# Most projections, value tiles, score bounds and modulation rows move from the opening stage into the first attention tile of a transformer block

## The chip, the cores and the metric

One Trainium2 chip, 8 cores, the same program on each, one batch element per core, no traffic between cores. The metric is device time in microseconds of the slowest core. TensorE (PE) multiplies, VectorE (DVE) and ScalarE (ACT) work on whole tiles, GpSimd (POOL) does some element work and issues software-driven DMAs in its own program order, SyncE (SP) issues the rest of the DMAs in its order. Each engine runs its list in order, and waits on semaphores.

## The reference

```python
mod = silu(c) @ wmod                      # (8, 6*1024): sa, ca, ga, sb, cb, gb
ga, gb = sign * max(|g|, 0.25)
h = layernorm(x) * (1 + ca) + sa          # x: (8, 2048, 1024)
q = rope(h @ Wq); k = rope(h @ Wk)        # 32 heads of 32
v = h @ Wv                                # 16 heads of 64
probs = softmax(q k^T / sqrt(32))         # 32 maps of 2048 x 2048
attn = (probs[2n] - lam * probs[2n+1]) @ v, rms-normed per head
x = x + ga * (attn @ Wo)
h = layernorm(x) * (1 + cb) + sb
# BitLinear: activations rounded to int8 by row, weights to {-1, 0, 1} by the mean of |w|
x = x + gb * bitlinear(silu(bitlinear(h, wg)) * bitlinear(h, wu), wd)   # inner size 4096
```

## The kernel before

**Opening stage.** The tokens come in four tiles of 512. `stats`, `moments`, `center1`, `affine` make the normalised and modulated `hch` (bf16, feature-major). `v_tiles` makes 32 value tiles (16 token chunks by two halves), which ACT copies into `v4` and SP stores to DRAM. Between them PE makes eight modulation rows (`mod(4)` to `mod(11)`), each of which needs its own slice of `wmod` in `wmb`. Then come 64 projections (q, then k: 8 feature blocks by 4 token tiles): 8 matmuls on PE, three rotary operations on DVE (lines 1120 to 1122), the sum on POOL (line 580), squares on ACT (line 950), a norm product on PE (line 707), and a store to DRAM by SP. During them ACT also sums the absolute values of the gate and up weights (`load_sum`, line 956). A chain of small operations then gives `mneg`, an upper bound of the scores, which the exponentials subtract, for all 32 maps at once.

**Attention.** 4 query tiles of 512 times 16 head pairs times 8 key blocks are 512 steps. In a step ACT takes two exponentials of 128 x 1024 (lines 966 and 968), and PE makes four score products for the next step, two for each exponential, and sixteen value products for the last one (line 791). Keys, queries and values of a pair come from DRAM (`load_qkv`, on SP, two buffers). At the end of a pair DVE divides (`normalize`, line 1181) before PE may overwrite the sums.

**Filler.** `_schedule` gives each step a list of other PE work, up to a cost of 2.45 in units of about four 512-column matmuls: output projection (O), gate and up (G, U), down (D), transposes. In the first tile (steps 0 to 127) nothing is ready, so that its steps have almost none. When a step's filler costs under 1.5, `scores(s + 1, True, todo)` issues the two score pairs apart, with the filler between them; otherwise all four products go out together, after both exponentials. Filler writes to two PSUM banks (`pv1` and `pm`) in turn, and a bank is free when its reader, mostly DVE, is done (`take`).

**The weight stream.** 68 pieces of 1 MB go through two buffers `wfp` in steps 4, 6, ... 138 (`wstep`): the gate and up weights made ternary straight into SBUF (`wgr`, `wur`), `wo`, the sums of `wd`, then `wd` made ternary and stored to DRAM. POOL issues the load of piece n when DVE has finished piece n - 2 (`load_w`), in its own order. DVE's program is also one list by steps: evacuation of the filler of step s, then the weight piece of step s. So DVE waits in line for a late piece, whatever stands behind it. Each core takes the same path.

Of the kernel before, what the change touches and what calls it, by code (L numbers as in the profile page):

```python
# [10 lines left out]
F32 = mybir.dt.float32  # L11
# [11 lines left out]
NCH = 8  # L23
# [25 lines left out]
def _host_constants():  # L49
    c = {}  # L50
    freq = (1.0 / THETA) ** (2.0 * _IDX / 32.0)
    ang = np.arange(S, dtype=np.float64)[None, :] * freq[:, None]
    c["costab"] = np.cos(ang).astype(np.float32)
    c["sintab"] = (np.sin(ang) * np.where(_EO == 0, 1.0, -1.0)[:, None]).astype(np.float32)
    c["id128f"] = np.eye(128, dtype=np.float32)
    sel = np.zeros((128, 256), np.float32)
    for d in range(8):
        sel[_ROW, 32 * d + 4 * d + _HEAD] = 1.0
    c["seltab"] = sel.astype(BFD)
    c["id128b"] = np.eye(128, dtype=np.float32).astype(BFD)  # L60
    c["id128h"] = np.eye(128, dtype=np.float16)
    return c
# [4 lines left out]
    ("id128f", [128, 128], F32), ("seltab", [128, 256], BF16), ("id128b", [128, 128], BF16),  # L67
# [16 lines left out]
def build_nc():  # L84
# [22 lines left out]

    dr["wdq"] = nc.dram_tensor("wdq", [D, INNER], FP8)
# [14 lines left out]
COST = {"O": 2.0, "G": 1.0, "U": 1.0, "D": 1.0, "AT": 0.3, "XT": 0.2, "PT": 0.2, "WS": 0.2}  # L123
PARTS = {"G": 2, "U": 2, "D": 8}
ROOM = 2.45
LN_GAP = 12


def _schedule():
# [3 lines left out]
    turns, sums = [("AT", dd) for dd in range(NQT * NDUO)], [("WS", 1)]  # L133
# [19 lines left out]
    def due(key):  # L153
# [6 lines left out]
        if kind == "WS":  # L160
            return 107
        if kind == "O":
# [5 lines left out]
            return None if d is None else max(d, 128 * (t // 4 + 1) + O_AFTER)  # L168
# [4 lines left out]
        if kind == "G" and key[2] == 0 and key[3] == 0:  # L173
            return latest((("XT", t, 1), 1))
        if kind == "PT":
            return latest((("U", t, NIB - 1), 3 + key[2] // 3))
        return 0

    s, used = 0, 0.0
    lines = (turns, sums, outs, lead, stream)  # L180
    ready = lambda line: line and due(line[0]) is not None and due(line[0]) <= s
    while any(lines):
        pick = next((line for line in lines if ready(line)), None)
        if pick is None:
            s, used = s + 1, 0.0
            continue
        if used + COST[pick[0][0]] > ROOM or (pick[0][0] in "GUD" and used + COST[pick[0][0]] > 2.45):
            s, used = s + 1, 0.0
            continue
# [3 lines left out]
        done[key[:3]] = s  # L193
# [3 lines left out]
def _emit(nc, dr):  # L197
# [41 lines left out]
    c_sel = at(base, "c_sel", [128, 256], BF16)  # L239
# [17 lines left out]
    nmx = at(base, "nmx", [32, 8], F32)  # L257
    nqk = at(base, "nqk", [32, 2], F32)
    mcol = at(base, "mcol", [32, 1], F32)
    mdiag = at(base, "mdiag", [32, 32], F32)  # L260
# [9 lines left out]
    sp_ = ExitStack()  # L270
    xt = [at(sp_, f"xt{i}", [128, 8 * QT], F32) for i in range(2)]
    hch = [at(sp_, f"h{i}", [128, S], BF16) for i in range(NCH)]
    wA = at(sp_, "wA", [128, 8 * 1024], BF16)
    wB = at(sp_, "wB", [128, 8 * 1024], BF16)
    costab = at(sp_, "s_costab", [128, S], F32)
    sintab = at(sp_, "s_sintab", [128, S], F32)
    wmb = [at(sp_, f"wmb{i}", [128, 8 * 512], BF16) for i in range(2)]
    silb = at(sp_, "silb", [128, 8 * 128], BF16)
    v4 = [at(sp_, f"v4_{i}", [128, 64 * VW], BF16) for i in range(2)]
    t1r = [at(sp_, f"t1r{i}", [128, QT], F32) for i in range(2)]  # L280
    t2r = [at(sp_, f"t2r{i}", [128, QT], F32) for i in range(2)]
    qo = [at(sp_, f"qo{i}", [128, QT], BF16) for i in range(4)]
    sqb = [at(sp_, f"sqb{i}", [128, QT], BF16) for i in range(2)]
    mean1 = [at(sp_, f"mean1_{i}", [128, QT], F32) for i in range(2)]
    rs1 = [at(sp_, f"rs1_{i}", [128, QT], F32) for i in range(2)]
    msq1 = at(sp_, "msq1", [128, QT], F32)
    xb = [at(sp_, f"xb{i}", [128, QT], BF16) for i in range(4)]
    xs = [at(sp_, f"xs{i}", [128, QT], BF16) for i in range(4)]
    sp_.close()


    sa = ExitStack()
    kk = [at(sa, f"kk{i}", [128, 1024], BF16) for i in range(2)]
    vv = [at(sa, f"vv{i}", [128, NKC * VW], BF16) for i in range(2)]
    qq = [at(sa, f"qq{i}", [128, QT], BF16) for i in range(2)]
    eA = [at(sa, f"eA{i}", [128, 1024], BF16) for i in range(2)]
    eB = [at(sa, f"eB{i}", [128, 1024], BF16) for i in range(2)]
    rz = [at(sa, f"rz{i}", [128, 8], F32) for i in range(2)]
    nrm = [at(sa, f"nrm{i}", [128, QT], F32) for i in range(2)]
    dif = [at(sa, f"dif{i}", [128, 256], F32) for i in range(2)]  # L300
    sqd = [at(sa, f"sqd{i}", [128, 256], F32) for i in range(2)]
    ssq = [at(sa, f"ssq{i}", [128, 8], F32) for i in range(2)]
    mt = at(sa, "mt", [128, 8], F32)
    yr = [at(sa, f"yr{i}", [128, 8], F32) for i in range(2)]
    attb = [at(sa, f"attb{i}", [128, QT], BF16) for i in range(2)]
    attnq = [at(sa, f"attnq{i}", [128, QT], BF16) for i in range(NCH)]
    x2 = [at(sa, f"x2_{i}", [128, D], F32) for i in range(NX2)]
    hb = at(sa, "hb", [128, D], F32)
    xq = at(sa, "xq", [128, D], BF16)
    bst = [at(sa, f"bst{i}", [128, 12], F32) for i in range(2)]  # L310
    mv = [at(sa, f"mv{i}", [128, 2], F32) for i in range(NX2)]
    vx = at(sa, "vx", [128, 1], F32)
    rstd = [at(sa, f"rstd{i}", [128, 1], F32) for i in range(NX2)]
    hmx = at(sa, "hmx", [128, 1], F32)
    hinv = at(sa, "hinv", [128, 1], F32)
    hsc = at(sa, "hsc", [128, 1], F32)
    usc = at(sa, "usc", [128, 1], F32)
    gsc = [at(sa, f"gsc{i}", [128, 1], F32) for i in range(2)]
    fac = [at(sa, f"fac{i}", [128, 1], F32) for i in range(2)]
    rmx = [at(sa, f"rmx{i}", [128, NIB], F32) for i in range(2)]  # L320
    pmx = at(sa, "pmx", [128, 1], F32)
    m2c = at(sa, "m2c", [128, 1], F32)
# [12 lines left out]
    sw_.close()
# [1096 lines left out]
```

## Time and profile before

| | |
|---|---|
| median of 3 runs | 2252.96 us (2244.72 to 2328.95) |
| profiled execution | 2251.85 us, span 2250.8 us on core 7 |
| spans of the cores | 2223.3 to 2250.8 us |
| busy on core 7: PE, DVE, ACT, POOL | 1787.7, 1200.9, 1329.0, 386.9 us |
| granted TensorE clock, mean | 0.824 |
| DMA over the span | 280.15 MB, mean 124 GB/s |

Stage boundaries below are the first exponential of a tile: 419.3, 788.5, 1198.4 and 1596.3 us. A busy share of an engine is a mean over a stage; a step of attention cannot be shorter than what each of its engines must do in it.

### The profile page before, as it was taken

The numbers are of one execution on the slowest core, as the hardware profiler recorded it, in microseconds if no ns is written. First come the engines' busy times: TensorE is split into PE (matmuls) and PEld (weight loads), VectorE is DVE, ScalarE is ACT, GpSimd is POOL, SyncE is SP. The second block draws the span as 40 slices with busy tenths as digits, with TensorE's granted clock in tenths as the row PEclk, the third lists the DMA queues.
The fourth block names the chain that finished last, engine by engine and source line by source line (L and its number), as shares of the span: only waits on it lengthen the run. The fifth ranks groups of instructions, "written<-read, shape, count | busy, mean of one in ns | idle before, by whom it ended". The sixth has DMA issues, their size and how long they took to land.

```text
span 2250.8 us, 43160 instructions; the slowest of 8 cores (2223.3 to 2250.8 us)
## 1 busy us (share of the span) xinstructions
PE 1787.7 (79%) x15432; PEld 906.5 (40%) x15432; DVE 1200.9 (53%) x1914; ACT 1329.0 (59%) x1398; POOL 386.9 (17%) x452
## 2 busy tenths in 40 slices
PE   2458588567677668898989888898998889878997
PEld 0123133233344334444444444444444444434443
DVE  4352388477655675555433555544255554436673
ACT  2333356667677656677778766777877677631110
POOL 2132356122222321001101110110110011010000
PEclk8688799555555579899986999998699999869999
DMA  9969988456677761032241043233103223402324
GB/s 199 184 71 144 220 261 261 141 173 216 200 222 234 254 188 57 25 119 71 83 118 37 25 126 88 76 103 118 37 25 118 86 71 117 118 1 71 99 85 140
DMA packets 114934, 280.15 MB, mean 124 GB/s; under 512 B 12840, under 2 KB 49960, under 8 KB 106280
## 3 DMA queue, kind: packets, MB, share of 16 engines
q1 hardware_dynamic: 78840, 149.46, 23.7%
q0 software_dynamic: 35888, 127.93, 21.2%
q8 instruction: 130, 2.13, 0.4%
q14 instruction: 76, 0.62, 0.1%
HBM read 271.00 MB, written 25.23 MB: 132 GB/s over the span
## 4 chain that ended last, share of the span: by engine, by line
PE 45%; DMA 18%; DVE 17%; issue 11%; POOL 4%; ACT 3%; DVEq 1%; SPq 1%; POOLq 0%; ACTq 0%
PE pv L805 7%; PE pm L805 7%; PE pvz L791 7%; DMA wfp<-wd 5%; PE pm L819 5%; PE pb L771 4%; DMA qd<-qo 3%; PE pb L805 3%; DMA wmb<-wmod 2%; DMA kd<-qo 2%; DMA wfp<-wu 2%; ACT eB L968 2%; POOL yr L601 2%; DMA wds<-wdq 2%; PE pv L819 1%
## 5 line engine op out<-in xcount | busy, mean ns | idle before, releaser
L966 ACT ACTIVATE eA<-pb,mneg 128x1024 bf16<-128x1024 f32 x512 | 571.6, 1116 | 398.2 <-PE pb L772 389.6
L968 ACT ACTIVATE eB<-pb,mneg 128x1024 bf16<-128x1024 f32 x512 | 567.9, 1109 | 34.2 <-PE pb L778 34.0
L791 PE MATMUL pvz<-vv,eA 128*128 128x65 bf16 x4096 | 252.8, 214 | 103.9 <-DVE nrm L1181 103.4
L791 PEld LDWEIGHTS pvz<-vv,eA 128*128 128x128 bf16 x4096 | 208.4, 110 | 263.8 <-issue 210.7
L771 PE MATMUL pb<-qq,kk 32*128 32x512 bf16 x512 | 238.4, 466 | 44.7 <-ACT eA L966 12.7
L777 PE MATMUL pb<-qq,kk 32*128 32x512 bf16 x512 | 238.8, 466 | 33.6 <-ACT eB L968 33.2
L791 PE MATMUL pvz<-vv,eB 128*128 128x65 bf16 x4096 | 254.5, 214 | 0.0
L778 PE MATMUL pb<-qq,kk 32*128 32x512 bf16 x512 | 242.4, 473 | 0.0
L772 PE MATMUL pb<-qq,kk 32*128 32x512 bf16 x512 | 242.2, 473 | 0.0
L589 POOL TENSOR_TENSOR dif<-nrm 128x256 f32<-128x256 f32 x64 | 54.4, 849 | 950.5 <-DVE nrm L1181 950.5
L791 PEld LDWEIGHTS pvz<-vv,eB 128*128 128x128 bf16 x4096 | 202.3, 112 | 0.0
L819 PE MATMUL pm<-wds,pT 128*128 128x512 fp8e4 x608 | 157.9, 395 | 6.1 <-DMA wds<-wdq 4.3
L805 PE MATMUL pv<-wur,xq 128*128 128x512 fp8e4 x488 | 121.9, 392 | 7.1 <-DVE pr L1274 6.9
L805 PE MATMUL pm<-wgr,xq 128*128 128x512 fp8e4 x448 | 111.0, 389 | 2.4 <-DVE pr L1274 1.7
L580 POOL TENSOR_TENSOR qo<-t1r,t2r 128x512 bf16<-128x512 f32 x64 | 81.2, 1270 | 95.3 <-DVE t2r L1122 36.4
L950 ACT ACTIVATE sqb<-qo 128x512 bf16<-128x512 bf16 x64 | 40.1, 627 | 96.2 <-POOL qo L580 95.9
L1075 DVE TENSOR_SCALAR wgt<-wfp,hcol 128x2048 bf16<-128x2048 f32 x48 | 63.4, 1320 | 61.0 <-DMA wfp<-wd 26.3
L1285 DVE TENSOR_REDUCE rmx<-pr 128x1 f32<-128x512 f32 x128 | 87.8, 686 | 15.1 <-DVE pr L1281 3.7
L979 ACT ACTIVATE pr<-pb,gsc 128x512 f32<-128x512 f32 x16 | 11.0, 689 | 139.2 <-PE pb L805 139.2
L805 PE MATMUL pv<-wgr,xq 128*128 128x512 fp8e4 x384 | 92.9, 386 | 0.0
L1120 DVE TENSOR_TENSOR t1r<-pb,s_costab 128x512 f32<-128x512 f32 x64 | 44.3, 692 | 87.3 <-PE pb L735 58.3
L1315 DVE TENSOR_SCALAR pT<-pv 128x512 bf16<-128x512 f32 x80 | 55.3, 691 | 66.1 <-PE pv L862 66.1
(232 smaller groups left out, 2799.1 us busy)
## 6 DMA issues: line engine op xcount, KB each, us to landing
wds<-wdq SPq DMA_DIRECT2D x128, 512.0 KB, 4.1
wfp<-wd POOLq DMA_DIRECT2D x32, 1024.0 KB, 7.7
vv<-vd SPq DMA_DIRECT2D x64, 260.0 KB, 3.8
xt<-wg POOLq DMA_DIRECT2D x16, 1024.0 KB, 9.7
xt<-wu POOLq DMA_DIRECT2D x16, 1024.0 KB, 8.4
kk<-kd SPq DMA_DIRECT2D x128, 128.0 KB, 2.8
wfp<-wg POOLq DMA_DIRECT2D x16, 1024.0 KB, 5.9
wfp<-wu POOLq DMA_DIRECT2D x16, 1024.0 KB, 6.6
```

The source lines that it names most:

```text
L580: g.tensor_tensor(qo[m % 4][:], t1r[m % 2][:], t2r[m % 2][:], ALU.add).then_inc(sm("qo_set"), 1)
L771: t.matmul(pb0[:, 0:512], k[0:32, ks], q[0:32, :], start=True, stop=True, tile_position=(0, 0))
L772: t.matmul(pb0[:, 512:1024], k[64:96, ks], q[64:96, :], start=True, stop=True, tile_position=(64, 0)).then_inc(sm("sc_a"), 1)
L777: t.matmul(pb1[:, 0:512], k[32:64, ks], q[32:64, :], start=True, stop=True, tile_position=(32, 0))
L778: t.matmul(pb1[:, 512:1024], k[96:128, ks], q[96:128, :], start=True, stop=True, tile_position=(96, 0)).then_inc(sm("sc_b"), 1)
L791: ins = t.matmul(pvz[:, o:o + VW], e[:, 512 * h + 128 * c:512 * h + 128 * (c + 1)], va, start=(j == 0 and h == 0 and c == 0), stop=(j == 7 ...
L805: ins = t.matmul(b, xq[:, 128 * kc:128 * (kc + 1)], w[:, INNER * kc + 512 * ib:INNER * kc + 512 * (ib + 1)], start=(kc == 0), stop=(kc == 7))
L819: ins = t.matmul(b, pT[c % 2][:, 128 * ic:128 * (ic + 1)], wds[q % NWD][:, 512 * (ic % 8):512 * (ic % 8 + 1)], start=(ic == 0), stop=(ic = ...
L966: s_.activation(eA[s % 2][:], pb0[:], AF.Exp, scale=float(SCAL), bias=mneg[:, 2 * p:2 * p + 1]).then_inc(sm("exp_a"), 1)
L968: s_.activation(eB[s % 2][:], pb1[:], AF.Exp, scale=float(SCAL), bias=mneg[:, 2 * p + 1:2 * p + 2]).then_inc(sm("exp_b"), 1)
L1075: v.tensor_scalar(wgt[:], x[:], hcol[:, w:w + 1], None, ALU.is_gt).then_inc(sm("w_gt"), 1)
L1285: v.reduce_max(rmx[t % 2][:, ib:ib + 1], p[:], axis=AX.X, apply_absolute_value=True).then_inc(sm("p_max"), 1)
```

## The change

What it does:

- 56 of the 64 projections become filler P (steps 0 to 91). Projections are now ordered by pair of head pairs ("duo"): four k tiles, four q tiles. Duo 0 stays in the opening stage, duo d + 1 is made while the pairs of duo d attend. Rotary operations run on DVE in `evacuate`, the sum and now also the square on POOL (`rotate`), the store on SP one step later.
- 16 of the 32 value tiles become filler V (steps 9 to 50), the eight modulation rows filler R (steps 57 to 86, one weight buffer). Norm products and bounds are made by duo (NM, NB), with the square root on POOL (`bound`).
- `PACE` lets 1.9 units of projections into a step. Two PSUM banks as before.
- The two score pairs go out apart in every step before 126 but at a pair's first step.
- The weight stream has 100 pieces, all in attention: 32 sums of the gate and up weights on DVE (steps 2 to 67), those weights made ternary (69 to 134), `wo` (to 142), then `wd`'s sums (147 to 171) and ternary pieces (172 to 196). All ternary pieces go to DRAM; gate and up come back in 16 loads of 0.5 MB (`load_res`, from step 95 on), as SBUF is now laid out in regions that are used again.
- FFN filler starts at step 158 (before 144), down at 206 (before 180). The planner's last step stays 631. `gates` (10 operations on rows of 1024) moves from step 9 to step 116.

```diff
+COST = {..., "P": 1.0, "V": 1.0, "R": 1.0, "NM": 0.9, "NB": 0.1}
+PARTS = {"G": 2, "U": 2, "D": 8, "P": 2, "V": 2, "R": 2}
+NSUM, NWO, NWC = 32, 4, 100
+PACE = 1.9
+FFN_AT = 158
+DOWN_AT = 206
+def wstep(n):
+    return 2 + (21 * n) // 10 if n < 68 else 147 + (8 * (n - 68)) // 5
...
     def wpiece(n):
         if n < 32:
-            return "tern", n
-        if n < 36:
-            return "wo", n - 32
-        return ("sum", n - 4) if n < 52 else ("tern", n - 20)
-
-    def wstep(n):
-        return 4 + 2 * n
+            return "sum", n
+        if n < 64:
+            return "tern", n - 32
+        if n < 68:
+            return "wo", n - 64
+        return ("sum", n - 36) if n < 84 else ("tern", n - 52)
...
+        def load_res(r):
+            if r == 0:
+                y.wait_ge(sm("p_mm"), 64)
+            for i in range(2):
+                y.wait_ge(sm(f"wq_stored{i}"), 16 * (r + 1))
...
+        def rotate(m):
             g.wait_ge(sm("rope_step"), 3 * m + 3)
             if m >= 4:
                 g.wait_ge(sm(f"qk_stored{m % 4}"), 16 * (m // 4))
                 g.wait_ge(sm("sq_set"), m - 3)
             g.tensor_tensor(qo[m % 4][:], t1r[m % 2][:], t2r[m % 2][:], ALU.add).then_inc(sm("qo_set"), 1)
-            if m % 2 and 3 <= m < 59:
-                load_sum((m + 5) // 2)
+            g.wait_ge(sm("qo_set"), m + 1)
+            if m >= 4:
+                g.wait_ge(sm("norm_mm"), m // 4)
+            g.tensor_tensor(sqb[m % 4][:], qo[m % 4][:], qo[m % 4][:], ALU.mult).then_inc(sm("sq_set"), 1)
...
         v_tiles(0, 8)
         stats(2)
-        v_tiles(8, 16)
+        v_tiles(8, 12)
         stats(3)
-        v_tiles(16, 32)
+        v_tiles(12, 16)
...
-        for m in range(64):
+        for m in range(8):
...
-                if sum(COST[k[0]] for k in todo) < 1.5:
+                if (s < 126 or sum(COST[k[0]] for k in todo) < 1.5) and (s + 1) % 8:
                     scores(s + 1, True, todo)
                     continue
                 scores(s + 1)
...
-        s_.activation(sqb[m % 2][:], qo[m % 4][:], AF.Square).then_inc(sm("sq_set"), 1)
...
+            elif kind == "P" and key[2] == 1:
+                rope(key[1])
+            elif kind == "NM":
+                norm_max(key[1])
+            elif kind == "NB":
+                bound_max(key[1])
...
-            if s == 9:
+            if s == 116:
                 gates()
```

## Rows read from the trace of the kernel before

**Rows 1.** The page: span, busy tenths in 40 slices, granted clock, DMA share.

```profile
span 2250.8 us, 43160 instructions; the slowest of 8 cores (2223.3 to 2250.8 us)
...
PE   2458588567677668898989888898998889878997
...
PEclk8688799555555579899986999998699999869999
DMA  9969988456677761032241043233103223402324
```

**Rows 2.** Busy time by stage: window, length, engines' busy us, clock, DMA.

```profile
0.00:206.40 206.40, 98.64 (x498) 40.93 (x499) 73.22 (x97) 68.64 (x113) 50.46 (x49) 0.80 0.86 156
206.40:401.60 195.20, 146.25 (x593) 52.85 (x590) 137.11 (x199) 98.70 (x130) 98.23 (x95) 0.92 0.92 224
...
419.20:788.40 369.20, 265.14 (x2574) 146.53 (x2574) 232.79 (x211) 267.42 (x257) 93.55 (x111) 0.50 0.66 208
788.40:1198.30 409.90, 349.85 (x3522) 186.87 (x3520) 211.87 (x379) 289.76 (x288) 50.85 (x70) 0.87 0.31 92
```

**Rows 3.** The same windows view, first exponential of each step (line 966) alone.

```profile
419.20:788.40 369.20, 142.97 (x129) 0.50 0.66 208
...
736.70:850.20 113.50, 35.73 (x32) 0.61 0.67 212
...
455.80:489.80 34.00, 8.93 (x8) 0.50 0.51 174
```

**Rows 4.** Timeline of PE in the opening stage and at attention's start.

```profile
100.47 3.57 PE L682 MATMUL pm<-wmb,silb 128*128 128x512 bf16 x8 [12.47 <-DMA wmb<-wmod]
...
248.98 0.58 PE L707 MATMUL pvz<-sqb,c_sel 128*32 128x512 bf16 x1 [27.01 <-ACT sqb L950]
...
417.27 0.58 PE L771 MATMUL pb<-qq,kk 32*128 32x512 bf16 x1 [10.88 <-DMA vv<-vd]
```

**Rows 5.** Timeline of ACT in the opening stage.

```profile
74.87 5.77 ACT L908 ACTIVATE h<-xt,modc,capl 128x512 bf16<-128x512 f32 x8 [10.30 <-DVE xt L1042]
...
110.16 4.27 ACT L894 ACTIVATE xs<-xt 128x512 bf16<-128x512 f32 x8
...
128.71 5.76 ACT L908 ACTIVATE h<-xt,modc,capl 128x512 bf16<-128x512 f32 x8 [10.29 <-DVE xt L1042]
...
199.84 0.60 ACT L919 CAST v<-pv 128x512 bf16<-128x512 f32 x1 [1.14 <-PE pv L696]
```

**Rows 6.** Groups of instructions, 206.4 to 401.6 us: busy, mean ns, idle before.

```profile
L580 POOL TENSOR_TENSOR qo<-t1r,t2r 128x512 bf16<-128x512 f32 x64 | 81.2, 1270 | 95.3 <-DVE t2r L1122 36.4 <-DMA qd<-qo 33.9 <-DMA kd<-qo 11.4
...
L1120 DVE TENSOR_TENSOR t1r<-pb,s_costab 128x512 f32<-128x512 f32 x64 | 44.3, 692 | 87.3 <-PE pb L735 58.3 <-POOL qo L580 27.9
```

**Rows 7.** Groups of instructions on DVE, 417 to 800 us.

```profile
L1075 DVE TENSOR_SCALAR wgt<-wfp,hcol 128x2048 bf16<-128x2048 f32 x41 | 54.1, 1320 | 51.9 <-DMA wfp<-wd 21.4 <-DMA wfp<-wu 18.5 <-DMA wfp<-wg 11.6
...
L1071 DVE TENSOR_REDUCE wsp<-wfp 128x1 f32<-128x2048 f32 x16 | 36.6, 2285 | 33.9 <-DMA wfp<-wd 33.9
...
L1084 DVE SCALAR_TENSOR_TENSOR wqn<-wfp,nhcol,wgt 128x2048 fp8e4<-128x2048 f32 x10 | 24.3, 2429 | 1.6 <-DVE wgt L1075 1.4
```

**Rows 8.** Timeline of DVE, first and last of 16 ternary pieces of wd.

```profile
729.60 1.29 DVE L1075 TENSOR_SCALAR wgt<-wfp,hcol 128x2048 bf16<-128x2048 f32 x1 [1.27 <-DMA wfp<-wd]
...
839.43 1.28 DVE L1075 TENSOR_SCALAR wgt<-wfp,hcol 128x2048 bf16<-128x2048 f32 x1
```

**Rows 9.** Timeline of PE in a step with two units of filler.

```profile
1644.13 3.52 PE L805 MATMUL pv<-wgr,xq 128*128 128x512 fp8e4 x8
1647.49 0.41 PE L791 MATMUL pvz<-vv,eA 128*128 128x65 bf16 x8
...
1648.07 0.38 PE L771 MATMUL pb<-qq,kk 32*128 32x512 bf16 x1
...
1648.40 1.90 PE L805 MATMUL pm<-wur,xq 128*128 128x512 fp8e4 x8
```

**Rows 10.** One line's instructions on POOL: min/median/max ns.

```profile
L591 POOL TENSOR_TENSOR sqd<-dif x64: 612/612/2488, 442.3 to 1997.9; 128x256 f32<-128x256 f32 x64
```

More of the change, by code:

```diff
@@ L173, in due @@
         if kind == "G" and key[2] == 0 and key[3] == 0:
-            return latest((("XT", t, 1), 1))
+            d = latest((("XT", t, 1), 1))
+            return d and max(d, FFN_AT)
         if kind == "PT":
             return latest((("U", t, NIB - 1), 3 + key[2] // 3))
-        return 0
-    s, used = 0, 0.0
-    lines = (turns, sums, outs, lead, stream)
+        if kind == "D":
+            return DOWN_AT if t == 0 else 0
+        return 0
+    s, used, credit = 0, 0.0, 2.0
+    lines = (turns, sums, norms, outs, lead, proj, stream)
     ready = lambda line: line and due(line[0]) is not None and due(line[0]) <= s
+    held = lambda line: line is proj and s >= 9 and credit <= 0
     while any(lines):
[L183 to L188, printed above, removed]
+        pick = next((line for line in lines if ready(line) and not held(line)), None)
+        if pick is None or used + COST[pick[0][0]] > ROOM:
+            s, used, credit = s + 1, 0.0, min(credit + PACE, 2.0)
             continue
@@ L279, in _emit @@
[L279 to L286, printed above, removed]
@@ new lines, in _emit, with region @@
+    places = []
+    def region(lo):
+        st = ExitStack()
+        if lo:
+            at(st, f"skip{len(places)}", [128, int(256 * lo)], F32)
+        places.append(st)
+        return st
+    s1 = region(0)
+    xt = [at(s1, f"xt{i}", [128, 8 * QT], F32) for i in range(2)]
+    msq1 = at(s1, "msq1", [128, QT], F32)
+    s1.close()
+    s1 = region(0)
+    kk = [at(s1, f"kk{i}", [128, 1024], BF16) for i in range(2)]
+    vv = [at(s1, f"vv{i}", [128, NKC * VW], BF16) for i in range(2)]
+    qq = [at(s1, f"qq{i}", [128, QT], BF16) for i in range(2)]
@@ L339, in _emit @@
+    x2 = x2a + [at(s5, "x2_4", [128, D], F32)]
+    wds = [at(s5, f"wds{i}", [128, 4096], FP8) for i in range(NWD)]
+    s5.close()
+    pT, wmb = [pT0, pT1], [wmb0, wmb1]
     base.close()
@@ L361, in _emit @@
     bank_of, before = {}, {}
-    last, shut, nth = {}, {}, 0
+    ahead = {("P", m): bankQ[m % 4] for m in range(8)}
+    ahead.update({("NM", 0): pm[:, :], ("NM", 1): pv0, ("NB", 0): pv1[:, :]})
+    last, shut, nth = {0: ("NB", 0), 1: ("NM", 0)}, {}, 0
     for s in range(last_step + 1):
         for k in fill.get(s, []):
-            key = k[:3] if k[0] in PARTS else k
+            key = name(k)
             nth += 1
@@ L642, in pool_program @@
                 inverse_root(s // 16 - 1)
+            for m in range(8, 64):
+                if s == done[("P", m)]:
+                    rotate(m)
+            for d in range(1, NDUO):
+                if s == done[("NB", d)] + 1:
+                    bound(d)
+            for b in range(4, 12):
+                if s == (40 if b == 4 else done[("R", b - 1)] + 1):
+                    load_row(b)
             for t in range(NT):
@@ L936, in act_program @@
         affine(1)
-        v_out(0, 8)
+        for u in range(8):
+            v_out(u)
         squares(2)
@@ L940, in act_program @@
         affine(2)
-        v_out(8, 16)
+        for u in range(8, 12):
+            v_out(u)
         squares(3)
```

589 lines of the change are left out of this document (335 added, 254 removed).

## The prediction

> **What bounds the kernel now.** I read the page's slices first [rows 1]: PE's digits are low in the first seven slices (the opening stage) and 6 to 7 in the first attention tile, while from slice 16 on they are 8 or 9. The granted clock is 5, half of full speed, through the whole first tile. So the first 790 us are where TensorE has room. The windows by stage [rows 2] give it in us: the opening stage takes 419, of which PE is busy for 99 of 206, then 146 of 195 while the projections run. The first tile takes 369.2, PE busy 265 at clock 0.50, ACT 267. The second takes 409.9 with PE busy 350 at 0.87: there PE bounds.
>
> The first tile is bounded by nobody's work. Its 128 steps take 2.88 us each, and ACT's share of a step is 267.4/128 = 2.09 us. The rest is DVE, which stands in line for weight pieces: 52 us of idle time ahead of the ternary operation and 34 ahead of the sum, both ended by DMA [rows 7]. PE then waits for `normalize`. Eight steps took 34.0 us, 4.25 each, where `gates` came on top of pieces [rows 3].
>
> **The opening stage.** Removed from it: 56 projections, 16 value tiles, eight modulation rows. The timelines give the new times:
> - ACT ends its second `affine` at 74.9 + 5.8 = 80.6 [rows 5]. Before, it then copies eight value tiles, and a wait of 12.5 us for a modulation slice lies in between [rows 4]; its third squares start at 110.2. Now only value tiles are left, eight matmuls each at up to 1.9 us [rows 9], two of them ready: six more and a slow start give 13, so 93.6.
> - From third squares to the end of the third `affine` it is 128.7 + 5.8 - 110.2 = 24.3 us. Nothing in it changes: 117.9.
> - Four value copies instead of eight and two rows: about 6.5, so 124.4. The fourth tile the same: 124.4 + 24.3 + 6.5 = 155.2.
> - Eight projections. DVE needs three operations of 0.69 plus gaps, 2.16 each [rows 6]; with the first product ahead that is 19, then the sum on POOL, 1.3: 175.5, and about 1 for the last square.
> - Before, from the end of the projections (401.6) to the first exponential (419.3) it is 17.7, most of it the store and the 10.9 us wait for the first load [rows 4]. The bound's chain is now on POOL; it lies beside that. 176.5 + 18 = 195.
>
> So attention starts at 195 instead of 419: **-224**. The stall of 27 us that the projections met when their stores queued behind weight loads [rows 4] is inside what goes. Uncertain is the first value weight, which now loads beside x: plus or minus 10.
>
> **The first tile, what PE needs.** At full clock eight matmuls take up to 1.9 and start-to-start about 1.74, sixteen value products 0.58 (1647.49 to 1648.07), four score products together 0.33 (to 1648.40) [rows 9]. Issued apart the two pairs cost 0.33 each, which is PE time that the change adds: +0.33 a step. With 1.9 units: 1.65 + 0.58 + 0.66 = 2.89 us. ACT: 2.09 plus 16 value copies and 8 modulation rows of 0.6 [rows 5], under 0.2 us more per step; covered. Score pairs apart let ACT work during the filler, so that PE can be the only bound: lower end 2.89.
>
> **What DVE needs in it.** Until step 69: 42 projections of 2.16 = 91; 32 sums of 2.29 [rows 7] and a gap = 75; normalising and the rest of attention, some 2.5 a pair = 20; norm maxima and bounds, about 9. Sum 195 in 69 steps, 2.83 each. Steps 69 to 92: 14 projections 30, 11 ternary pieces of 1.32 + 2.43 [rows 7] 41, attention 8, bounds 5 = 84 in 23 steps, 3.65 each. So DVE and PE are both full, with two banks between them: the rotary operations of one tile must be over before the next but one can start, one step later. A weight piece of 2.3 to 3.8 us falls in between in every second step, behind whichever stands the next rotary operation. Two nearly full engines with one step of slack do not reach their floor. I take 3.3 for the first 69 (228 us) and 4.1 for the next 23 (94). The ends: 2.89 below; above, 4.25, the step that DVE's queue gave before [rows 3].
>
> **Steps 92 to 128.** No filler; 17 ternary pieces, now with a store to DRAM each. The nearest rows are those of wd, also with stores: from the first to the last of 16 it is 109.8 us, 7.3 a piece, twice the 3.75 of DVE's own work [rows 8]. The ring of two buffers sets that: load, wait, work, then the next load. Gate and up rows are longer and before came in at 5.3 to 5.8 a piece without a store, so I take 6.5: 110 plus 10 for `gates` = 120 (3.3 a step).
>
> First tile: 228 + 94 + 120 = 442 against 369: **+73**.
>
> **Second tile.** FFN filler starts 14 steps later and meets 32 pieces of wd. Steps 128 to 147: 42 + 12 = 54 with little filler. 147 to 172, sums: DVE 2.29/1.56 + 0.35 + 1.5 of FFN work = 3.3, taken as 3.5: 88. 172 to 196: a piece every 1.6 steps at 7.3 us [rows 8] makes 4.4 a step: 106. Ten steps without filler 24. Fifty at 3.15: 158. Sum 430 against 410: **+20**. Third tile: it takes in 15 units that the second could not hold, at 0.87, less what hides: **+7**. The fourth tile and the end have the same plan: 0.
>
> The 16 extra loads of 0.5 MB and 32 stores of 0.25 MB are 16 MB more; they lie in steps 69 to 140, where DMA stood at about 0.66 of its engines' time [rows 2, 3]. Cover gone, 16 MB at 208 GB/s would be 77 us of transfer, of which at most a part stalls.
>
> **Sum:** 2250.8 - 224 + 73 + 20 + 7 = 2127; around the span lies 1 us: 2128. The median of the runs shown is 1 us over the profiled time, no difference.
>
> **Rivals.**
> 1. *All hidden.* DVE waits for pieces in its spare time only, the 92 steps take 2.89 (266), the other 36 three (108): 374, and so 2128 - 68 = 2060. For it: DVE's sum until step 69 is just under PE's. Against: before, with far less on DVE, waits for DMA still reached PE. 0.17.
> 2. *The queue stops all three.* A late piece holds DVE, DVE holds the bank, PE stops, POOL issues the next load late because `rotate` waits before it. 92 steps of 4.25 = 391, and the last 36 at the 3.55 of 736.7 to 850.2 [rows 3] = 128: 519, 77 more than forecast: 2205. 0.15.
> 3. *GpSimd is held up.* POOL's square took 0.61 us as a rule and up to 2.49 [rows 10]; the long ones fall on DVE's ternary operations. 28 rotations and squares in steps 69 to 92, locked out for 45% of the time by 1.9 us on average: 24 us, if each reaches PE: 2152. 0.12. This is what the Trainium skill states (SBUF — State Buffer, Who interferes with whom): a GpSimd operation and a VectorE operation in a two-port mode, or with two SBUF inputs, exclude each other for the whole instruction; the rotary operations, with one input in PSUM, would not. The row of 2.49 agrees with it.
> 4. *The other side: the clock stays at half.* It was 0.50 in all of the first tile [rows 2]. At half clock eight matmuls take 3.52 [rows 9], and a step 1.9 units x 1.72 + 1.0 + 1.1 = 5.4: 92 steps are 497, 175 more than forecast: 2303, slower by 2%. Against it: with that much work PE would never rest, and in the same view the second step after filler began already ran at twice the speed. No gain is left from 4.85 us a step on ((566 - 120)/92). 0.05.
>
> **Chances.** My forecast 0.51, the rivals as given. Range 2055 to 2205: from rival 1 to rival 2. A difference under 2% (45 us) is about what cannot be told from none. Faster by more than that means under 2208: forecast, rivals 1 and 3 and most of 2, 0.90; within 2% 0.06; slower 0.04.
>
> **What would show it.** First exponential at 185 to 205 (first step). Steps 0 to 92 at 3.3 to 4.1 with a clock of 0.8 or more, DVE busy over 80% and PE's idle time ended by DVE's rotary operations (second). DMA ahead of DVE's ternary pieces, spaced by some 6.5 us, after step 92 (third). A second tile of about 430. The forecast is wrong if stores of q and k land late, so that a pair's first score waits for its load; if the clock is at 0.5; or if the weight stream falls behind and the FFN waits for `load_res` at step 158.

## The result and the profile after

| | before | after |
|---|---|---|
| median on the same chip | 2253.81 us (2244.72 to 2328.95) | 2334.07 us (2333.57 to 2342.41, 4 runs) |
| span of the profiled execution | 2250.8 us, core 7 | 2341.4 us, core 4 |
| DMA over the span | 280.15 MB | 297.02 MB |

The ratio is 1.0379, 95% interval 1.0337 to 1.0421: slower by 3.8%, where I had forecast faster by 5.5%. In some executions, whatever the kernel, the cores of one die (0 to 3 or 4 to 7) show a lower granted clock and take some per cent longer; ratios leave those executions out, and where the profile is of one, the cores of the other die are compared. Below, "ratio" is always against the kernel before, with its interval, and the windows are those of each kernel's slowest core. The page of the kernel after, line by line beside [rows 1]:

```profile
span 2341.4 us, 43446 instructions; the slowest of 8 cores (2306.1 to 2341.4 us)
...
PE   2356875745565567756899889989889899878997
...
PEclk9777997877675557867799999999689999959999
DMA  9805657555668685555522413332303233211324
```

PE's low digits now last until slice 19 (1112 us, about step 200), and from there on the two pages are alike. The windows by step say how much each stretch took. The boundaries are the first exponentials of steps 0, 92, 128, 168, 200 and 256. Columns as in [rows 2]. After:

```profile
0.00:198.60 198.60, 75.49 (x400) 30.70 (x400) 92.32 (x128) 57.88 (x93) 65.39 (x62) 0.78 0.60 122
198.60:675.00 476.40, 319.54 (x2545) 142.07 (x2546) 273.51 (x327) 208.74 (x209) 204.39 (x211) 0.80 0.62 155
675.00:811.90 136.90, 74.02 (x743) 41.22 (x742) 88.84 (x84) 75.36 (x73) 42.58 (x53) 0.52 0.75 236
811.90:957.60 145.70, 99.30 (x957) 52.98 (x956) 94.95 (x107) 87.16 (x85) 38.39 (x52) 0.68 0.66 212
957.60:1114.10 156.50, 98.41 (x877) 51.03 (x876) 115.58 (x148) 74.81 (x75) 39.06 (x45) 0.75 0.56 173
1114.10:1287.10 173.00, 155.78 (x1601) 82.00 (x1600) 82.55 (x154) 127.66 (x128) 15.47 (x21) 0.93 0.34 103
```

The same steps in the kernel before:

```profile
419.20:681.80 262.60, 189.47 (x1844) 104.53 (x1844) 170.25 (x153) 192.08 (x185) 62.66 (x73) 0.50 0.61 194
681.80:788.40 106.60, 75.66 (x732) 42.00 (x730) 62.53 (x59) 75.34 (x72) 30.88 (x38) 0.50 0.78 241
788.40:936.50 148.10, 113.13 (x1079) 60.75 (x1078) 91.34 (x141) 90.84 (x90) 26.19 (x38) 0.78 0.31 98
936.50:1037.80 101.30, 91.78 (x945) 48.90 (x944) 56.08 (x108) 74.86 (x76) 9.39 (x12) 0.98 0.26 79
1037.80:1198.30 160.50, 144.94 (x1500) 77.21 (x1498) 64.44 (x132) 124.06 (x122) 15.27 (x20) 0.88 0.34 96
```

The opening gives back 220.6 us. Steps 0 to 92 cost 213.8 more, steps 92 to 128 30.3, and the second tile 65.3 (55.2 of it in steps 168 to 200). The third tile costs 4, the fourth and the tail differ by -1 each. The slowest core is also the one that loses most in steps 0 to 92: the eight cores take 448.3 to 476.4 us there, median 458.8, where before the median was 261.6.

No engine is full where the time is lost: in steps 0 to 92 PE is busy for 67% and DVE for 57%. So waits come first. The waits of PE from 198 to 812 us, that is, of the whole first tile (total us, how many, the longest):

```profile
PE pvz L912 <- DVE nrm L1325: 47.5, 10, 11.8
PE pv L802 <- DMA wmb<-wmod: 31.8, 3, 14.6
PE pb L892 <- DMA vv<-vd: 29.2, 3, 19.4
PE pm L802 <- DMA wmb<-wmod: 28.2, 3, 16.1
```

Two of the four are products of modulation rows waiting for their own weight slice: 60.0 us in six waits, all of them in steps 0 to 92. The others reach beyond step 92. In steps 0 to 92 alone (198.6 to 675.1 us) they are

```profile
PE pvz L912 <- DVE nrm L1325: 21.3, 6, 5.9
PE pb L892 <- DMA vv<-vd: 19.4, 1, 19.4
PE pv L956 <- DVE attb L1342: 12.8, 3, 5.7
PE pm L956 <- DVE attb L1342: 8.1, 2, 5.4
```

PE's waits of these steps add up to 158 us: 60 for the rows, 65 that DVE ended (only 10 of them a rotary operation), 19 for one load of values, the rest in small pieces. The waits of DVE in the whole tile show it standing in line as well, for PE and for weight pieces:

```profile
DVE t1r L1244 <- PE pv L828: 52.1, 14, 18.4
DVE t1r L1244 <- PE pm L828: 42.4, 13, 12.5
DVE wgt L1202 <- DMA wfp<-wg: 32.2, 7, 14.9
...
DVE wgt L1202 <- DMA wfp<-wu: 19.2, 7, 4.8
```

How one such wait stops everything is seen between two row products. PE:

```profile
569.70 3.57 PE L802 MATMUL pv<-wmb,silb 128*128 128x512 bf16 x8 [12.10 <-DMA wmb<-wmod]
...
574.83 1.90 PE L828 MATMUL pm<-h,wqb 128*128 128x512 bf16 x8
...
581.38 1.04 PE L828 MATMUL pm<-h,wqb 128*128 128x512 bf16 x4
597.00 1.87 PE L802 MATMUL pv<-wmb,silb 128*128 128x512 bf16 x4 [14.59 <-DMA wmb<-wmod]
```

POOL in the same time:

```profile
579.31 1.26 POOL L679 TENSOR_TENSOR qo<-t1r,t2r 128x512 bf16<-128x512 f32 x1 [15.92 <-DVE t2r L1246]
580.78 1.77 POOL L683 TENSOR_TENSOR sqb<-qo 128x512 bf16<-128x512 bf16 x1 [0.20 <-POOL qo L679]
582.50 0.95 POOL L649 DMA_DIRECT2D wmb<-wmod  x1
583.45 0.56 POOL L732 DMA_DIRECT2D wgq<-wqn  x1
584.00 0.53 POOL L726 DMA_DIRECT2D wfp<-wg  x1
```

DVE in the same time:

```profile
579.82 1.83 DVE L1202 TENSOR_SCALAR wgt<-wfp,hcol 128x2048 bf16<-128x2048 f32 x1
```

The product of 569.70 frees the one buffer at 573.3 (569.70 + 3.57). The next load is issued only at 582.50, after `rotate` of the step, which itself had to wait for the DVE operations of a projection that PE could only do after the same wait. PE does its little filler and then stands still at the next row until 597.00. So of the 27 us from one row to the next 9 are the wait for the issue and 14.5 the load. The product after the wait runs at half clock (3.57 us for eight matmuls against 1.90 a step later, and 1.87 for four at 597.00). The Trainium skill describes the same cycle (TensorE: Matmul & The Clock Gate, section "HAM oscillation — how this bites in real kernels"): a kernel whose products are short beside the wait for the next slice falls back to the low clock each time. The two waits shown, of 12.10 and 14.59 us, agree, and the mean clock of the 92 steps is 0.80.

### The profile page after: what moved, and what is told of

Its sections match the earlier page's. It is cut to its first block, busy times and chain, and to the rows that moved or that the text cites. A ratio compares the mean times of both kernels' runs of the same rounds, so it can differ in the third digit from the quotient of the medians.

```text
span 2341.4 us, 43446 instructions; the slowest of 8 cores (2306.1 to 2341.4 us)
## 1 busy us (share of the span) xinstructions
PE 1744.7 (75%) x15446; PEld 877.6 (37%) x15446; DVE 1295.3 (55%) x1981; ACT 1231.5 (53%) x1269; POOL 497.2 (21%) x566
## 2 busy tenths in 40 slices
DMA packets 121048, 297.02 MB, mean 127 GB/s; under 512 B 13832, under 2 KB 53000, under 8 KB 112392
## 4 chain that ended last, share of the span: by engine, by line
PE 47%; DVE 17%; DMA 13%; issue 13%; POOL 4%; ACT 3%; SPq 1%; DVEq 1%; POOLq 0%; ACTq 0%
PE pv L926 7%; PE pvz L912 7%; PE pm L926 7%; PE pm L940 5%; PE pb L892 5%; DMA wmb<-wmod 4%; DMA wfp<-wu 3%; PE pb L926 2%; ACT eB L1092 2%; POOL yr L716 2%; DMA wfp<-wd 1%; DMA wds<-wdq 1%; DVE wgt L1202 1%; PE pv L828 1%; PE pvz L926 1%
## 5 line engine op out<-in xcount | busy, mean ns | idle before, releaser
L912 PE MATMUL pvz<-vv,eA 128*128 128x65 bf16 x4096 | 236.9, 206 | 102.1 <-DVE nrm L1325 101.6
L892 PE MATMUL pb<-qq,kk 32*128 32x512 bf16 x512 | 222.2, 434 | 83.5 <-DMA vv<-vd 31.9
L898 PE MATMUL pb<-qq,kk 32*128 32x512 bf16 x512 | 225.2, 440 | 17.5 <-ACT eB L1092 17.5
L912 PE MATMUL pvz<-vv,eB 128*128 128x65 bf16 x4096 | 237.5, 207 | 0.0
L704 POOL TENSOR_TENSOR dif<-nrm 128x256 f32<-128x256 f32 x64 | 51.6, 806 | 852.9 <-DVE nrm L1325 852.7
L899 PE MATMUL pb<-qq,kk 32*128 32x512 bf16 x512 | 227.0, 443 | 0.0
L893 PE MATMUL pb<-qq,kk 32*128 32x512 bf16 x512 | 225.8, 441 | 0.0
L912 PEld LDWEIGHTS pvz<-vv,eB 128*128 128x128 bf16 x4096 | 186.4, 107 | 0.0
L940 PE MATMUL pm<-wds,pT 128*128 128x512 fp8e4 x672 | 177.1, 400 | 6.3 <-DMA wds<-wdq 3.9
L1198 DVE TENSOR_REDUCE wsp<-wfp 128x1 f32<-128x2048 f32 x48 | 109.5, 2282 | 36.5 <-DMA wfp<-wu 14.6
L1207 DVE SCALAR_TENSOR_TENSOR wqn<-wfp,nhcol,wgt 128x2048 fp8e4<-128x2048 f32 x48 | 117.8, 2454 | 8.3 <-DVE wgt L1202 8.0
L926 PE MATMUL pv<-wgr,xq 128*128 128x512 fp8e4 x424 | 107.2, 395 | 18.0 <-DVE pr L1418 18.0
L1429 DVE TENSOR_REDUCE small<-pr 128x1 f32<-128x512 f32 x128 | 87.8, 686 | 14.4 <-DVE pr L1425 2.8
L892 PEld LDWEIGHTS pb<-qq,kk 32*128 32x128 bf16 x512 | 47.4, 93 | 125.1 <-issue 105.5
```

The source lines that it names most:

```text
L892: t.matmul(pb0[:, 0:512], k[0:32, ks], q[0:32, :], start=True, stop=True, tile_position=(0, 0))
L893: t.matmul(pb0[:, 512:1024], k[64:96, ks], q[64:96, :], start=True, stop=True, tile_position=(64, 0)).then_inc(sm("sc_a"), 1)
L898: t.matmul(pb1[:, 0:512], k[32:64, ks], q[32:64, :], start=True, stop=True, tile_position=(32, 0))
L899: t.matmul(pb1[:, 512:1024], k[96:128, ks], q[96:128, :], start=True, stop=True, tile_position=(96, 0)).then_inc(sm("sc_b"), 1)
L912: ins = t.matmul(pvz[:, o:o + VW], e[:, 512 * h + 128 * c:512 * h + 128 * (c + 1)], va, start=(j == 0 and h == 0 and c == 0), stop=(j == 7 ...
L926: ins = t.matmul(b, xq[:, 128 * kc:128 * (kc + 1)], w[:, INNER * kc + 512 * ib:INNER * kc + 512 * (ib + 1)], start=(kc == 0), stop=(kc == 7))
```

## The experiments

Theory at the start: the loads of the modulation rows, one buffer taken in turn by load and product, stop PE (a wait that my sum did not have). Rival: DVE's line of late weight pieces does it all, and the rows' waits only take its place.

**Without the rows' loads (e1).**

```diff
-                if s == (40 if b == 4 else done[("R", b - 1)] + 1):
-                    load_row(b)
+            if s == 40:
+                load_row(4)
...
-                t.wait_ge(sm("row_in"), 16 * (b - 3))
+                t.wait_ge(sm("row_in"), 16)
```

> The changed kernel, but only the first of the eight modulation rows' weight slices is loaded (the other seven products reuse it, so those rows are wrong); every matmul, copy and wait on PE stays. Theory A (the rows' one buffer makes load and product take turns, 13 us a load, and PE stands at each): steps 56 to 92 fall from 7 us to under 4.2 and the time by 80 to 110 us, to about 2240. Theory B (DVE and the two filler banks hold PE, the row loads only coincide): the 60 us of PE's waits for these loads turn into waits for DVE, the time falls by under 20 us, to about 2320.

Measured: 2281.68 us, ratio 1.0145 (1.0117 to 1.0174), about 53 us less than after. Its windows for steps 0 to 92 and 92 to 128:

```profile
201.10:614.60 413.50, 314.77 (x2546) 140.95 (x2547) 277.27 (x328) 208.93 (x209) 196.18 (x202) 0.86 0.58 160
614.60:753.00 138.40, 73.50 (x745) 40.94 (x743) 87.46 (x83) 75.21 (x73) 41.73 (x56) 0.52 0.76 238
```

The 63 us that steps 0 to 92 gain lie in steps 56 to 92, the rows' own (236.5 to 170.6 us), and the clock rises with them. So the rows' waits are real time and not a mere change of name. The two windows are of different cores; by the median of the eight cores steps 0 to 92 fall from 458.8 to 409.9, by 49 us. The run leaves out the turns on one buffer and the traffic of seven loads together, and does not tell them apart. And 413.5 is still far from 322: something else costs more.

**The rows spread (e2).** The first five of the rows come earlier, so that a row comes every 6 to 9 steps from step 43 on; the first load goes out at step 28.

```diff
-        elif d >= 5:
-            lo, hi = ((4, 7), (7, 10), (10, 12))[d - 5]
-            for i, b in enumerate(range(lo, hi)):
-                tiles.insert(3 * i + 2, ("R", b))
+        if d >= 4:
+            for i, b in enumerate((2 * d - 4, 2 * d - 3)):
+                tiles.insert((3, 9)[i] if d == 4 else (2, 7)[i], ("R", b))
```

> The changed kernel with the same eight rows, one every 6 to 9 steps from step 43 to 88 instead of every 3 to 4 from 57 to 86, and the first load at step 28 instead of 40. All work is kept. Theory A: a load has 20 us or more to land, the time falls by 60 to 100 us, to about 2250. Theory B: as before within 15 us. If A holds but the 2 MB of each load also delay the key and value loads, the gain is half of that.

Measured: ratio 1.0231 (1.0203 to 1.0259), some 33 us less than after, with the same work and the same bytes. PE's wait for rows in steps 0 to 92 fell from 60.0 us to 8.7, while the waits behind DVE's `normalize` rose from 21.3 to 36.7. Steps 0 to 92 took 429.8 us, so some 47 of the 63 us come back with every byte still loaded in the tile: this much was distance. The 16 us that are left to 413.5 may be the traffic or the waits that rose; which is not shown.

**Score pairs as before (e3).**

```diff
-                if (s < 126 or sum(COST[k[0]] for k in todo) < 1.5) and (s + 1) % 8:
+                if sum(COST[k[0]] for k in todo) < 1.5:
```

> The changed kernel with the score pairs issued as before (all four products together where the filler costs 1.5 or more). If issuing apart costs PE 0.33 us a step and gains nothing, the time falls by 25 to 30 us, to about 2305. If it frees ACT and so shortens a step, the time rises by 20 us or more. If PE mostly waits for others, it stays within 10 us of 2334.

Measured: 2329.18 to 2413.83 us, which gives no ratio. Cores 0 to 3 of the profiled execution can be compared (clock 0.841 to 0.845, in the kernel after 0.841 to 0.849). Their spans are 2292.9 to 2307.3 us against 2309.7 to 2324.3: 25 us less by the median. About 20 of it lie in steps 0 to 92, which take 426.0 to 440.1 us on these cores against 449.1 to 462.7. So in this kernel sending the pairs apart cost about what PE's own 0.33 us a step come to, and gained nothing. The pair of kernels with rows in the opening stage, below, shows less of it.

**Small sums (e4).** The 32 sums of gate and up weights read 64 of 2048 columns; loads unchanged.

```diff
-                v.reduce_sum(wsp[:, c:c + 1], x[:], axis=AX.X, apply_absolute_value=True)
+                v.reduce_sum(wsp[:, c:c + 1], x[:, 0:64] if c < 32 else x[:], axis=AX.X, apply_absolute_value=True)
```

> The changed kernel, but the 32 sums of the gate and up weights read 64 of 2048 columns (the scales are wrong): 2.2 us less of DVE each in steps 2 to 67, 70 us in all; all loads are kept. Theory B (DVE bounds the filled steps): the time falls by 40 to 70 us, to about 2275. Theory A: DVE has time to spare there, the time falls by under 20 us.

Measured: ratio 1.0321 (1.0292 to 1.0349), about 13 us less than after. The two intervals overlap, so the 13 are uncertain. It takes away nearly all of the 73.0 us that the sums kept DVE busy (32 of 2.28 us). In steps 0 to 92 cores 4 to 7 of its profiled execution take 422.6 to 448.0 us, against 448.3 to 476.4 on the same cores after, some 28 us less by the median. By either figure well under half of the work that was taken away comes back: DVE's throughput is not the main thing that bounds these steps, as long as the loads come as before.

**wd's pieces small (e5).** All 32 pieces of the second tile's stream load and work on 64 columns.

```diff
-                g.dma_start(dst if c < 32 else dst.rearrange("p (i c) -> p i c", i=4),
-                            wchunk_src(c))
+                g.dma_start(dst if c < 32 else dst[:, 0:64],
+                            wchunk_src(c) if c < 32 else bass.AP(dr["wd"], (c % 16) * 64, [[D, 128], [1, 64]]))
```

> The changed kernel, but the 32 pieces of wd in steps 147 to 196 load and work on 64 of 2048 columns (its weights are wrong); their stores and all waits are kept. If these pieces, in one line with the FFN's evacuations on DVE, make the second tile long, steps 128 to 200 fall from 302 us to about 240 and the time by 50 to 60 us. If the FFN's own work sets these steps, under 20 us.

Measured: 2269.24 us, ratio 1.0100 (1.0078 to 1.0122), about 63 us less than after. Its windows for steps 128 to 168 and 168 to 200:

```profile
801.30:931.00 129.70, 99.45 (x957) 52.92 (x957) 68.80 (x107) 87.01 (x85) 34.95 (x51) 0.68 0.43 134
931.00:1041.10 110.10, 87.41 (x878) 47.46 (x877) 61.35 (x148) 74.41 (x75) 27.32 (x46) 0.84 0.23 70
```

62 of the 63 us are in these two: 145.7 to 129.7 and 156.5 to 110.1. So the second tile's loss of 65 is wd's stream beside the FFN. In the kernel after, DVE around 1047 us:

```profile
1041.34 1.29 DVE L1202 TENSOR_SCALAR wgt<-wfp,hcol 128x2048 bf16<-128x2048 f32 x1 [3.02 <-DMA wfp<-wd]
...
1047.25 1.28 DVE L1202 TENSOR_SCALAR wgt<-wfp,hcol 128x2048 bf16<-128x2048 f32 x1
1048.71 2.35 DVE L1207 SCALAR_TENSOR_TENSOR wqn<-wfp,nhcol,wgt 128x2048 fp8e4<-128x2048 f32 x1 [0.17 <-DVE wgt L1202]
1050.97 0.20 DVE L1318 RECIPROCAL rz<-pvz 128x8 f32<-128x8 f32 x1
```

And PE, whose value products wait for what follows that reciprocal:

```profile
1052.59 0.60 PE L912 MATMUL pvz<-vv,eA 128*128 128x65 bf16 x8 [4.80 <-DVE nrm L1325]
```

At a pair's end PE needs `normalize`, and this stands behind a piece that has landed and takes 3.6 us (1.28 + 2.35). The load of this piece is not late; a full piece in DVE's line is enough for this wait. The run takes load and work away together, so how the 63 us divide between them is not shown.

**Rows in the opening stage (e6).** Rows 4 to 9 use the two old `wmb` buffers ahead of attention, between the value tiles and after the eight projections; only rows 10 and 11 are left as filler (steps 69 and 79). All work is done. The core of the edit:

```diff
+        elif d >= 6:
+            tiles.insert(4, ("R", d + 4))
...
         v_tiles(8, 10)
+        row_ahead(4)
+        row_ahead(5)
         v_tiles(10, 12)
         stats(3)
         v_tiles(12, 14)
+        row_ahead(6)
+        row_ahead(7)
         v_tiles(14, 16)
```

> The changed kernel with six of the eight modulation rows made in the opening stage (four in the two gaps of 19.5 us in which PE waits for the normalised tokens, two behind the first projections; loads follow one another on two buffers as before), the last two at steps 69 and 79. All work is kept. Theory A: attention starts at 200 to 205 as in the changed kernel, the filled steps end at 85 instead of 92 and hold no wait for a row, the time is that of e1 or better: 2260 to 2285. If the loads delay the tokens or key weights, attention starts 10 to 20 us later and half of the gain is lost. Theory B: 2315 to 2335.

Measured: 2282.59 us, ratio 1.0151 (1.0129 to 1.0172). Steps 56 to 92 take 171.1 us, as without the loads (170.6), with all rows made and every byte of `wmod` loaded. In place of it the first exponential comes at 209.4 instead of 198.6. Six of the loads have left the tile here, so this alone does not part the turns on one buffer from the traffic; that the turns are most of it rests on the rows spread, above.

**The same with score pairs as before (e7).** The edit of the third experiment on top of the last.

> e6 with the score pairs issued as before the change. From the undisturbed die of e3: 5 to 15 us under e6. If issuing apart is worth something once the rows no longer stop PE, 5 to 20 us over e6.

Measured: 2273.50 us, ratio 1.0109 (1.0084 to 1.0133). Against 1.0151 that is some 9 us less, at the edge of the two intervals; by the median of the eight cores steps 0 to 92 take 393.8 us against 402.1. Sending the pairs apart in filled steps was no help in either pair of kernels, and it cost some 9 us here and some 25 in the third experiment.

**The gate and up stream small, first row's load only (e8).** Built on the first experiment; 62 of the 64 gate and up pieces are 64 columns wide, in load, sum and ternary work.

```diff
+                small = c < 32 and not (kind == "tern" and c < 2)
-                g.dma_start(dst if c < 32 else dst.rearrange("p (i c) -> p i c", i=4),
+                g.dma_start(dst[:, 0:64] if small else dst if c < 32 else dst.rearrange("p (i c) -> p i c", i=4),
```

> e1 (one row load), and in addition 62 of the 64 pieces of the gate and up weights load and work on 64 of 2048 columns (weights wrong), so that in steps 0 to 128 hardly any weight stream is left. PE's own work for projections, values, scores stays. If DVE's and DMA's weight stream makes the filled steps longer than PE's own 3.07 us, steps 0 to 92 fall from 413 us (e1) to about 300 and steps 92 to 128 from 138 to about 90. If PE's own work and the two banks set them, steps 0 to 92 stay over 370.

Measured: 2175.65 us, ratio 0.9683 (0.9657 to 0.9709), 104 us less than the first experiment. Windows for steps 0 to 92 and 92 to 128:

```profile
208.30:570.20 361.90, 304.26 (x2545) 137.44 (x2546) 189.91 (x332) 209.41 (x209) 188.36 (x204) 0.89 0.28 68
570.20:663.20 93.00, 75.22 (x744) 41.53 (x743) 34.40 (x81) 75.12 (x73) 34.88 (x56) 0.53 0.56 175
```

Of the parts that a run took away the stream is the largest in the first tile: 51.6 us in steps 0 to 92 and 45.4 in 92 to 128. The 51.6 are seen in PE's waits: those that DVE ended fall from 69.6 to 38.3 us and the one for values `vv` from 15.9 to 5.9, while PE's busy time falls from 314.8 to 304.3. So the stream cost in two ways, in DVE's line and, less, by making another load late. The small sums alone, with all loads kept, gave less than this.

**A slower planner (e9).** On the seventh: 1.15 units of projections a step from step 54 on, so that they end at step 104.

```diff
-            s, used, credit = s + 1, 0.0, min(credit + PACE, 2.0)
+            s, used, credit = s + 1, 0.0, min(credit + (PACE if s < 54 else 1.15), 2.0)
```

> e7 with the projections of the last three duos spread over steps 54 to 104 (pace 1.15 units a step instead of 1.9, which ended at 84). All work is kept. If steps 84 to 128 were long only because the weight stream's ring (load, wait, work, next load) sets them, with PE idle, the same PE work placed there hides and steps 56 to 128 fall from 309 us (e7) to 270 to 290: 2240 to 2255. If the sum of stalls goes with the number of projection steps, the time stays within 10 us of 2273.

Measured: 2270.96 us, ratio 1.0084 (1.0056 to 1.0112), which can't be told from 1.0109. Steps 56 to 128 take 300.6 us against 309.3, and not the 270 to 290 that I had hoped for. What was spread in steps is not cheaper in sum. It has the lowest ratio of the versions with all their work, and is still not below the kernel before.

**Rotary work small (e11).** On the eighth: the rotary operations of 56 projections handle 64 of 512 columns.

```diff
+            w = 512 if m < 8 else 64
-            v.tensor_tensor(t1r[m % 2][:], ps, costab[:, tok(ts)], ALU.mult).then_inc(rp, 1)
+            v.tensor_tensor(t1r[m % 2][:, 0:w], ps[:, 0:w], costab[:, tk], ALU.mult).then_inc(rp, 1)
```

> e8 (one row load, gate and up pieces small) and in addition the rotary operations of the 56 moved projections work on 64 of 512 columns (q and k wrong): 2.16 us of DVE becomes about 0.6. If, without a weight stream, DVE's reading of the two banks still holds PE, steps 0 to 92 fall from 362 us (e8) to under 330. If PE's own work, its clock and the small chains at each duo (norm products, transposes) set them, they stay over 345.

Measured: 2153.84 us, ratio 0.9569 (0.9503 to 0.9635). Steps 0 to 92:

```profile
200.20:528.80 328.60, 277.07 (x2500) 133.25 (x2547) 110.75 (x333) 207.84 (x209) 188.56 (x204) 0.94 0.34 76
```

Another 33 us go. With DVE busy for a third of the time PE is busy for 84% at a clock of 0.94, and the steps take 3.57 us on average. On core 7, which has equally many PE records in both runs, steps 0 to 92 fall from 357.2 to 326.5 us: 21 of these 31 are PE's waits (60.7 to 39.6) and 9 its busy time (297.7 to 288.3), which goes with the higher clock.

**Sums on ACT (e12).** On the ninth: ACT takes the sums of the gate and up pieces, as it did in the opening stage before.

```diff
+            for n in range(NSUM):
+                if s == wstep(n):
+                    s_.wait_ge(sm(f"w_in{n % 2}"), 16 * (n // 2 + 1))
+                    s_.activation(wfp[n % 2][:], wfp[n % 2][:], AF.Abs, accum_out=wsp[:, n:n + 1]).then_inc(sm("w_used"), 1)
```

> e9 with the 32 sums of the gate and up weights on ACT (absolute value with accumulation, 1.9 us each), which made them before the change too. If DVE's line (sum, rotary operations, evacuations) is what delays PE in steps 0 to 67, the time falls by 15 to 30 us against e9. If a late load now holds ACT, and with it the exponentials, it rises by 10 us or more.

Measured: 2319.31 us (2306.52 to 2373.3), no ratio; the profiled span is 2305.5 against 2272.0 of the ninth. ACT now stands for the late pieces, here from 200 to 500 us:

```profile
ACT wfp L1140 <- DMA wfp<-wu: 31.1, 10, 6.8
ACT wfp L1140 <- DMA wfp<-wg: 29.1, 7, 7.3
```

The wait moved with the work, to an engine on which every step's exponentials stand behind it: steps 0 to 92 take 411.7 us against 383.7 of the ninth.

## Why the prediction was wrong

**The first step held.** First exponential at 198.6; forecast 195, with 185 to 205 as its test. Everything that the opening stage was to lose, it lost.

**The step that failed: 3.3 and 4.1 us a step in steps 0 to 92.** Forecast 322 us, measured 476.4 (5.18 a step). PE was busy for 319.5 us of them, where my floor of 2.89 a step had 266, and stood still for 157 where the forecast left 56. So about a third of the 154 us is PE's own work running longer than I had priced it, and two thirds are waits. I had priced that work at full clock; the clock's mean was 0.80. The ladder of runs splits the 154 us in another way, in the order in which each part was taken away:

| steps | forecast | after | rows loaded once | and stream small | and rotary small | before |
|---|---|---|---|---|---|---|
| 0 to 92 | 322 | 476.4 | 413.5 | 361.9 | 328.6 | 262.6 |
| 0 to 92, median of the eight cores | | 458.8 | 409.9 | 357.1 | 329.9 | 261.6 |
| 92 to 128 | 120 | 136.9 | 138.4 | 93.0 | 95.7 | 106.6 |
| first tile | 442 | 613.3 | 551.9 | 454.9 | 424.3 | 369.2 |

- 63 us (49 by the median): the rows' loads. My working had the rows as 0.6 us copies on ACT and no load: the term stood at nothing, without a reason. I had the wait of 12.5 us for a modulation slice before my eyes [rows 4], as time saved in the opening stage. It had moved with the step. With one buffer, seven reloads of 12.3 to 14.4 us each had the three to six steps between two rows to hide in, and their issue stood behind `rotate` on POOL. That term, seven times 12.5 less what hides, was there to be priced.
- 52 us (53 by the median): the stream of weight pieces. I had counted DVE's work for them and a little waiting. I had expected PE to stand behind DVE's rotary operations, with its two banks; in steps 0 to 92 only 10 of PE's 158 us of waits ended with one of these, against 42 with `normalize` and `attb` at the ends of pairs. Without the stream the waits that DVE ended fell by 31 us, and the one for values `vv` by 10.
- 40 us: even with both gone the steps take 361.9, not 322. The floor of 2.89 was near (a step of two full units starts at 261.73, 264.79 and 267.86 us: 3.07, so 92 would be 282), but 361.9/92 = 3.93 is 1.04 over that floor, where my allowance for two nearly full engines came to 0.61 (3.50 on average). The 322 had included the stream's work on DVE, which this run leaves out, so the miss is larger than 40. Making the rotary work small gives 33 back (27 by the median), two thirds of it in waits and one third in PE's busy time. Even then the steps take 328.6 against a floor of 266: on core 7 PE is busy for 288 of 326.5 us and waits 40. What that last part is was not taken apart.

The share of DVE that I had as a test, over 80% busy, was 57%: these steps aren't bound by DVE's total work, but by waits, of PE for its rows and of PE and DVE for each other. That DVE stands for pieces was [rows 7]'s message, and I had used it for the kernel before and then went back to adding up work. Of my three signs of a wrong forecast one came in part: a load of `vv` held a pair's first score for 19.4 us. The clock was not at 0.5 in these steps, and no product of the FFN waited for `load_res`. The clock, 0.80, just met my test of 0.8 or more, and still was part of the miss.

The price of 0.33 us a step for score pairs issued apart was of the right order and rather high (0.33 times 92 is 30 us; about 20 by the third experiment, 8 by the seventh). What I had expected in return, a PE held up by nothing but its own work, did not come.

**Steps 92 to 128.** Forecast 120, measured 136.9. The third step's mechanism is right: with small pieces the steps take 93.0, and DMA ends a wait of DVE ahead of 11 of the 17 pieces. Its price is too low by 17, as the pieces come 8.2 apart (678.3 to 808.9 us) and not 6.5.

**The second tile.** Forecast 430, measured 475.2. The wd pieces are named in the forecast at 7.3 us each; from 985.7 to 1112.6 us sixteen of them come 8.5 apart. What was missing is what stands behind them: `normalize` and the FFN's evacuations. With small pieces the tile takes 410.3 us, 65 less.

**Third and fourth tile, the end.** +4, -1 and -1 against +7, 0 and 0: held.

**The rivals.** Rival 2, the queue that stops all three engines, was nearest in kind, with PE's row load as a second way into it; but the bank that DVE holds was little of it, and its end of 4.25 us a step came from a kernel that had no filler to hold up. The measured time lies beyond the times of all four rivals. Rival 1 (all hidden) fell. Rival 3 (GpSimd held up) is visible and small: POOL's square takes 1.04 us alone and 1.77 beside the ternary operation at 579.82, which itself takes 1.83 where 1.28 is usual, as the rule of the Trainium skill that I had cited (SBUF — State Buffer, "Who interferes with whom") would have it. Over the tile its mean is 1.235: 56 times 0.2 is 11 us of POOL. PE waited for a square once, 7.2 us, and not in steps 0 to 92. Rival 4 had the right side and the wrong reason: the clock was 0.80 and not 0.50, and eight matmuls took 1.90 in undisturbed steps. Its point of no gain, 4.85 us a step, held; it was passed by waits, with the lower clock as a part. I had given the slower side 0.04, because only the clock led there; a stall that leads there had no entry.

**What stays open.** The loads' and pieces' parts were taken away in one order only, so their sizes overlap by an unknown amount. No single run has both streams small; added up, the eighth's 0.9683 and the fifth's gain of 0.028 would be 0.94, near the forecast of 0.945, which says nothing for the forecast: that kernel would leave out work that the forecast had counted. A wait of 19.4 us at step 48, for the values `vv` of the next pair, which landed 19.1 us after their issue at 387.31, is seen in the trace and was not tried alone. Whether some 16 us of the rows' part are traffic is open too. Nor was a slower pace for wd's pieces: the second token tile's `pT` and the fifth x buffer lie in the space of the weight buffers and wait for the stream's end.

## What to carry to other kernels

- When a step moves, move its load with it in the sum: list its buffers, how many loads take turns on them and what stands ahead of the issue, and compare "load plus wait for the issue" with the distance between two uses. The wait that one books as saved at the old place is the first candidate at the new one.
- Spare time of an engine with an in-order program is no room if that engine also waits for DMA. Adding up its work gives the lower end only; what counts is who stands behind each piece. Here a DVE that was busy for 57% of the time ended 65 of PE's 158 us of waits.
- A stage without filler does not take a weight stream for little. Made small, some 40 pieces in steps 0 to 92, with filler beside them, gave 52 us (1.3 each), 17 in steps 92 to 128, without, gave 45 (2.7 each), and the 32 of `wd` gave 63 (2.0 each). What a piece costs is read from a run, and not from how full the stage looks.
- Price PE's work at the clock that its waits leave it. After each long wait shown the next products ran at half clock.

## What the runs showed of the hardware

- A slice of `wmod` (1 MB as stored in bf16, loaded by POOL's queue) lands in 12.3 to 14.4 us beside the weight stream; with six of the eight rows in the opening stage the last two took 9.9 to 11.6, and with the rows spread the eight took 9.1 to 21.8. The 1 MB weight pieces of the same queue took 8.0 in the median.
- The granted clock went with the waits: over the same 92 steps, with the same matmuls, it is 0.80 after, 0.86 without the rows' loads, 0.89 with the stream small, 0.94 with the rotary work small as well. Before, with so little on PE, it was 0.50.
- On POOL a multiply of bf16 by bf16 (128 x 512) takes 1.04 us, the sum of two f32 tiles of the same shape 1.26.
